# The last group's expert tiles: own banks, threefold buffers, and gate-up of the next tile between this one's steps

**Profile.** How to read it: one execution, slowest core, us unless ns; L and a number is a source line. 1 busy time by engine, 2 the same in 40 slices (tenths; PEclk the granted TensorE clock), 3 DMA queues, 4 the chain that set the end, 5 groups by cost and what they waited for, 6 DMA issues and landing times.

```text
span 4358.2 us, 89597 instructions
## 1 busy us (share of the span) xinstructions
PE 3886.1 (89%) x24432; PEld 2889.3 (66%) x24432; DVE 3288.9 (75%) x4286; ACT 3164.2 (73%) x5570; POOL 2882.9 (66%) x2357
## 2 busy tenths in 40 slices
PE   7888999988999899998999889998999989999764
PEld 4665677765777567766677657775577756776521
DVE  6996499975998669975899749996599866997412
ACT  6995499945998379964899449993599837996310
POOL 5995199933998259961899529993399825997100
PEclk9999899989999899998999899998999989999797
DMA  4111044421443234440344314442144312443053
GB/s 136 53 53 61 31 135 148 149 77 56 149 145 125 64 101 147 148 130 25 128 146 145 109 36 141 145 142 76 61 145 146 127 60 94 150 148 119 24 198 135
DMA packets 181985, 480.58 MB, mean 110 GB/s; under 512 B 23056, under 2 KB 25872, under 8 KB 165264
## 3 DMA queue, kind: packets, MB, share of 16 engines
q1 hardware_dynamic: 169360, 435.86, 30.7%
q0 software_dynamic: 12416, 42.21, 2.9%
HBM read 407.67 MB, written 61.93 MB: 108 GB/s over the span
## 4 chain that ended last, share of the span: by engine, by line
PE 36%; ACT 27%; issue 20%; DVE 9%; POOL 4%; ACTq 1%; DVEq 0%; POOLq 0%; DMA 0%; SPq 0%
ACT v_tok L847 12%; PE ps L454 11%; ACT dA L807 9%; PE ps L488 5%; DVE hs L1139 5%; PE ps L562 4%; POOL hC L1330 4%; PE ps L551 4%; PE ps L471 3%; PE ps L708 3%; PE ps L698 1%; PE ps L463 1%; ACT hT L779 1%; ACT hs L908 1%; PE ps L672 1%
## 5 line engine op out<-in xcount | busy, mean ns | idle before, releaser
L1330 POOL TENSOR_TENSOR hC<-hs,c_bc 128x512 f32<-128x512 f32 x2048 | 2552.7, 1296 | 220.3 <-DVE hs L1139 177.3
L1139 DVE TENSOR_TENSOR_SCAN hs<-dA,ps 128x512 f32<-128x512 f32 x2048 | 2373.7, 1206 | 198.4 <-PE ps L562 155.8
L847 ACT ACTIVATE v_tok<-x1T,b_tok 128x512 f32<-128x512 f32 x2048 | 1403.1, 710 | 60.3 <-PE ps L562 44.6
L807 ACT ACTIVATE dA<-dtT,a_neg 128x508 f32<-128x508 f32 x2048 | 1425.2, 709 | 16.2 <-DVE hs L1139 11.5
L551 PE MATMUL ps<-ident,hC 128*128 128x128 f32 x8192 | 1245.6, 275 | 46.5 <-POOL hC L1330 11.9
L562 PE MATMUL ps<-ident,v_tok 128*128 128x128 f32 x8192 | 1242.6, 274 | 22.8 <-ACT v_tok L847 14.3
L562 PEld LDWEIGHTS ps<-ident,v_tok 128*128 128x128 f32 x8192 | 976.2, 141 | 400.1 <-issue 277.4
L551 PEld LDWEIGHTS ps<-ident,hC 128*128 128x128 f32 x8192 | 943.0, 140 | 120.4 <-POOL hC L1330 115.7
L471 PE MATMUL ps<-w_gu,x2T 128*128 128x512 f32 x1216 | 642.2, 629 | 19.3 <-ACT x2T L784 11.2
L1346 POOL TENSOR_TENSOR v_tok<-alibi,negm 128x2048 f32<-128x2048 f32 x32 | 144.4, 4513 | 414.8 <-DVE hs L1193 346.6
L488 PE MATMUL ps<-w_down,hT 128*128 128x512 f32 x608 | 317.1, 614 | 82.5 <-ACT hT L779 82.4
(11 more groups left out here) (156 smaller groups left out, 3177.3 us busy)
## 6 DMA issues: line engine op xcount, KB each, us to landing
c_bc<-c_dram SPq DMA_DIRECT2D x512, 256.0 KB, 3.3
w_gu<-in_gu SPq DMA_DIRECT2D x128, 1024.0 KB, 7.0
w_down<-in_down SPq DMA_DIRECT2D x128, 512.0 KB, 3.8
xg<-xs_dram SPq DMA_DIRECT2D x120, 260.0 KB, 3.7
ys_dram<-pbc SPq DMA_DIRECT2D x120, 256.0 KB, 3.4
x_raw<-in_x SPq DMA_DIRECT2D x8, 1024.0 KB, 6.3
dA<-in_ctx SPq DMA_DIRECT2D x8, 1024.0 KB, 5.3
uT<-k_one SPq DMA_DIRECT2D x128, 64.0 KB, 2.0
```

The costliest lines, as they stand in the source:

```text
L807: act_fn(dA[:, c, :, 1:P], dtT[:, c, :].rearrange("p (b t) -> p b t", b=GB)[:, :, 1:P], ACT.Exp, scale=a_neg[:, c, bass.ds(n, 1)]).then_in ...
L847: act_fn(v_tok[:, slot, b, :], u_tok[:, b, :], ACT.Copy, scale=b_tok[:, b, bass.ds(n, 1)]).then_inc(v_act, 1)
L1139: v.tensor_tensor_scan(hs[:, c, :], dA[:, c, :, :].rearrange("p b t -> p (b t)"), bank(4 + (DC * j + c) % 3), 0.0, ALU.mult, ALU.add).then ...
L1330: g_.tensor_tensor(hC[:, c, :], hs[:, c, :], c_bc[:, j % AHEAD, :], ALU.mult).then_inc(hc_done, 1)
```

**Old kernel.**

| | before |
| --- | --- |
| median of three runs | 4361.53 us |
| the profiled execution's own time | 4359.92 us |
| its span | 4358.2 us |
| TensorE busy | 3886.1 us (89%) |
| VectorE busy | 3288.9 us (75%) |
| ScalarE busy | 3164.2 us (73%) |
| GpSimd busy | 2882.9 us (66%) |
| TensorE busy from 4150 to 4200 us | 31.96 of 50 us, granted clock 0.98 |
| DMA engines busy in the same 50 us | 0.55, at 203 GB/s |

**Reference program.**

```python
shared = jax.nn.silu(x @ shared_gate_w) * (x @ shared_up_w) @ shared_down_w
logits = x @ router_w
top_val, top_idx = jax.lax.top_k(logits, K)                  # K = 2 of E = 8
probs = jnp.zeros_like(logits).at[jnp.arange(T)[:, None], top_idx].set(jax.nn.sigmoid(top_val))
xin = probs.T[:, :, None] * x[None]
gu = jnp.einsum('etd,edf->etf', xin, gate_up_w)              # D = 512 -> 2 * 256
gate, up = jnp.split(gu, 2, axis=-1)
h = jax.nn.silu(gate) * up
expert_out = jnp.einsum('eti,eid->etd', h, down_w)           # 256 -> D = 512
combined = shared + expert_out.sum(axis=0)
```

**Change tried.** In the last group alone, tile q of a round gets PSUM bank 1 + q for gate-up and bank 5 + q for the down product, bank 0 holds the transposed rows and bank 4 the transposed h. Down weights and results are kept threefold, in buffers that are idle by then (`hs`, `hC`). TensorE runs, for tile t: gate-up of tile t + 1, transpose of h of tile t, transpose of the rows of tile t + 2, down product of tile t. The loads are issued up to three tiles ahead.

```diff
--- before.py
+++ after.py
@@ -142,6 +142,8 @@
         pT = c_bc
         ao_q = pbc
         yo = pbc
+        down_of = [hs[:, 0:2, :], hs[:, 2:4, :], w_down[:, :, :]]
+        yo_of = [pbc[:, :], hC[:, 0, :], hC[:, 1, :]]
         x1 = x1p[:, :, 0:D]
         xT = [x2T[:, :, q * P:(q + 1) * P] for q in range(TPR)]
         rows_of = [x2T, w_gu[:, 2, :, :]]
@@ -219,6 +221,8 @@
         d_ready = sem("d_ready")
         d_taken = sem("d_taken")
         ys_out = sem("ys_out")
+        last_down_in = [sem(f"last_down_in{q}") for q in range(TPR)]
+        last_ys_out = [sem(f"last_ys_out{q}") for q in range(TPR)]
         xg_in = [sem(f"xg_in{q}") for q in range(TPR)]
         xt_ready = sem("xt_ready")
         xT_done = sem("xT_done")
@@ -416,29 +420,43 @@
             t0 = (GROUPS - 1) * (TILES + 1)
             sp.wait_ge(xs_out, 16 * 2 * GB * GROUPS)
             sp.wait_ge(acc_done, 3 * GROUPS)
-            load_rows(0, 0)
+
+            def last_down(q, e):
+
+                sp.dma_start(down_of[q], a["down"][e]).then_inc(last_down_in[q], 16)
+
+            for q in range(TPR):
+                load_rows(q, q)
             e = tile_owner(0)
             load_gu(0, e)
-
-            def tail_tile(r, q, more):
+            last_down(0, e)
+            e = tile_owner(1)
+            last_down(1, e)
+            sp.wait_ge(gu_ready, u0)
+            load_gu(1, e)
+            e = tile_owner(2)
+            load_gu(2, e)
+            sp.wait_ge(d_ready, u0 + 1)
+            last_down(2, e)
+
+            def last_tile(r, q, more):
 
                 tile = r * TPR + q
-                e = tile_owner(tile)
-                sp.wait_ge(d_ready, u0 + tile + 1)
-                load_down(e)
-                if more:
-                    load_rows(tile + 1, (q + 1) % TPR)
-                    e = tile_owner(tile + 1)
-                    sp.wait_ge(gu_ready, u0 + tile)
-                    load_gu((q + 1) % TPR, e)
+                if more:
+                    e = tile_owner(tile + TPR)
+                    sp.wait_ge(gu_ready, u0 + tile + 1)
+                    load_gu(q, e)
+                    sp.wait_ge(d_ready, u0 + tile + 2)
+                    last_down(q, e)
+                    load_rows(tile + TPR, q)
                 sp.wait_ge(d_taken, t0 + tile + 2)
-                sp.dma_start(ys_dram.rearrange("(t p) d -> t p d", p=P)[tile], yo[:, :]).then_inc(ys_out, 16)
+                sp.dma_start(ys_dram.rearrange("(t p) d -> t p d", p=P)[tile], yo_of[q]).then_inc(last_ys_out[q], 16)
 
             with sp.Fori(0, ROUNDS - 1) as r:
                 for q in range(TPR):
-                    tail_tile(r, q, True)
+                    last_tile(r, q, True)
             for q in range(TPR):
-                tail_tile(ROUNDS - 1, q, q < TPR - 1)
+                last_tile(ROUNDS - 1, q, False)
             sp.wait_ge(x_in, 16 * GROUPS)
             sp.wait_ge(ctx_in, 16 * GROUPS)
             sp.wait_ge(mask_in, 16 * GROUPS)
@@ -758,10 +776,47 @@
             pe.wait_ge(acc_done, 3 * GROUPS)
             for s in range(16):
                 shared_slot(GROUPS - 1, s)
-            with pe.Fori(0, ROUNDS) as r:
+
+            G = GROUPS - 1
+            X_BANK, GU_BANK, H_BANK, D_BANK = 0, 1, 4, 5
+
+            def last_x(r, q):
+
+                pe.wait_ge(xg_in[q], 16 * (G * ROUNDS + r + 1))
+                pe.wait_ge(xT_done, G * TILES + r * TPR + q)
+                for c in range(DC):
+                    tr = nc.tensor.transpose(bank(X_BANK)[:, c * P:(c + 1) * P], xg[:, q, c * P:(c + 1) * P], ident[:, :])
+                tr.then_inc(xt_ready, 1)
+
+            def last_gu(r, q):
+
+                pe.wait_ge(xT_done, G * TILES + r * TPR + q + 1)
+                pe.wait_ge(gu_in[q], 16 * (G * (ROUNDS + 1) + r + 2 if q == 1 else G * ROUNDS + r + 1))
+                gu_terms(GU_BANK + q, lambda k: xT[q][:, k, :], q, 0, DC)
+
+            def last_step(r, q, ahead):
+
+                u = G * UNITS + GB + r * TPR + q
+                if ahead >= 1:
+                    last_gu(r + (q + 1) // TPR, (q + 1) % TPR)
+                turn_h(u, H_BANK)
+                if ahead >= 2:
+                    last_x(r + (q + 2) // TPR, (q + 2) % TPR)
+                pe.wait_ge(last_down_in[q], 16 * (r + 1))
+                pe.wait_ge(d_taken, G * (TILES + 1) + r * TPR + q - 1)
+                pe.wait_ge(hT_done, u + 1)
+                for k in range(2):
+                    m = mm(bank(D_BANK + q), hT[:, k, :], down_of[q][:, k, :], start=(k == 0), stop=(k == 1))
+                m.then_inc(d_ready, 1)
+
+            last_x(0, 0)
+            last_x(0, 1)
+            last_gu(0, 0)
+            with pe.Fori(0, ROUNDS - 1) as r:
                 for q in range(TPR):
-                    for s in range(16):
-                        tile_slot(GROUPS - 1, r, q, s)
+                    last_step(r, q, 2)
+            for q in range(TPR):
+                last_step(ROUNDS - 1, q, TPR - 1 - q)
 
 
         @block.scalar
@@ -779,15 +834,15 @@
                 act_fn(hT[:, :, :], bank(k_bank)[:, 0:NI].rearrange("p (k t) -> p k t", k=2),
                        ACT.Copy).then_inc(hT_done, 1)
 
-            def copy_x(t, q):
+            def copy_x(t, q, k_bank):
                 act.wait_ge(xt_ready, t + 1)
-                act_fn(xT[q], bank(7).rearrange("p (k t) -> p k t", k=DC), ACT.Copy).then_inc(xT_done, 1)
+                act_fn(xT[q], bank(k_bank).rearrange("p (k t) -> p k t", k=DC), ACT.Copy).then_inc(xT_done, 1)
 
             def tile_slot(g, r, q, s):
 
                 t, u = g * TILES + r * TPR + q, g * UNITS + GB + r * TPR + q
                 if s == 5:
-                    copy_x(t, q)
+                    copy_x(t, q, 7)
                 if s == 12:
                     act.wait_ge(ph_done, t + 1)
                     tanh(u, 7, p_half[:, 0:1])
@@ -964,10 +1019,25 @@
 
             for s in range(16):
                 shared_slot(GROUPS - 1, s)
-            with act.Fori(0, ROUNDS) as r:
+            G = GROUPS - 1
+
+            def last_step(r, q, more):
+
+                t = G * TILES + r * TPR + q
+                u = G * UNITS + GB + r * TPR + q
+                act.wait_ge(ph_done, t + 1)
+                tanh(u, 1 + q, p_half[:, 0:1])
+                copy_h(u, 4)
+                if more:
+                    copy_x(t + 2, (q + 2) % TPR, 0)
+
+            copy_x(G * TILES, 0, 0)
+            copy_x(G * TILES + 1, 1, 0)
+            with act.Fori(0, ROUNDS - 1) as r:
                 for q in range(TPR):
-                    for s in range(16):
-                        tile_slot(GROUPS - 1, r, q, s)
+                    last_step(r, q, True)
+            for q in range(TPR):
+                last_step(ROUNDS - 1, q, q == 0)
 
 
         @block.vector
@@ -1261,6 +1331,8 @@
             v.memset(mx[:, 0, 13:14], 0.0).then_inc(hc_done, DC)
             v.memset(mx[:, 0, 12:13], 0.0).then_inc(y_added, DC)
             v.memset(mx[:, 0, 11:12], 0.0).then_inc(ys_out, 16)
+            for q in range(TPR):
+                v.memset(mx[:, 1, 4 + q:5 + q], 0.0).then_inc(last_ys_out[q], 16)
             v.memset(xg[:, 0, :], 0.0).then_inc(xg_zero, 1)
             v.memset(v_sb[:, :, :, :], 1.0)
             normed_x(0, 0)
@@ -1276,10 +1348,23 @@
             group(GROUPS - 1, True, more=False)
             for s in range(16):
                 shared_slot(GROUPS - 1, s)
+            G = GROUPS - 1
+
+            def last_step(r, q):
+
+                t = G * TILES + r * TPR + q
+                u = G * UNITS + GB + r * TPR + q
+                dve.wait_ge(p_picked, t + 1)
+                v.tensor_reduce(p_half[:, :], p_own[:, :], AX.X, ALU.add).then_inc(ph_done, 1)
+                dve.wait_ge(ph_done, t + 1)
+                glu(u, 1 + q, p_half[:, 0:1])
+                dve.wait_ge(last_ys_out[q], 16 * (r + 1))
+                dve.wait_ge(d_ready, u + 2)
+                v.tensor_copy(yo_of[q], bank(5 + q)).then_inc(d_taken, 1)
+
             with dve.Fori(0, ROUNDS) as r:
                 for q in range(TPR):
-                    for s in range(16):
-                        tile_slot(GROUPS - 1, r, q, s)
+                    last_step(r, q)
             add_rows(GROUPS - 1)
             norm(4 * GROUPS - 1, acc, acc, out_done)
 
@@ -1376,7 +1461,8 @@
             with pool.Fori(0, ROUNDS) as r:
                 for q in range(TPR):
                     pick_p(GROUPS - 1, r, q)
-            pool.wait_ge(ys_out, 16 * (TILES * GROUPS + 1))
+            for q in range(TPR):
+                pool.wait_ge(last_ys_out[q], 16 * (ROUNDS + 1))
             fetch_rows(GROUPS - 1)
             pool.wait_ge(out_done, GB * GROUPS)
             pool.dma_start(out_g[GROUPS - 1], acc[:, :, :]).then_inc(stored, 16)
```

**Effect.** New time over old: 0.9881, so faster.

| | before | changed |
| --- | --- | --- |
| median | 4360.25 us (4 runs) | 4305.95 us (4 runs, 4304.39 to 4314.12) |
| ratio to the kernel before | | 0.9881, 95% interval 0.9863 to 0.9899 |
| span of the profiled execution | 4358.2 us | 4302.7 us |
| first load of rows issued | 4148.42 | 4144.92 |
| first gate-up of an expert tile starts | 4155.52 | 4152.50 |

The kernel became 54.3 us faster, 1.2%. Of the 55.5 us between the two spans, 52.2 lie between the first load of rows and the end of the last copy (172.8 us before, 120.7 us after). Behind the last copy both kernels take 37 us.

The account below looks back on a forecast made before the run. TensorE was taken to bound the tiles, DMA close behind. Start 4157.0, gate-up 3.7, hole 2, fourteen periods 96.6 and last tile 4 end at 4263 instead of 4321, 58 us earlier: 4304 us, between 4288 and 4326.

Parts of the forecast that it names:

- one serial chain: Last group's fifteen expert tiles: everything shares bank 7, no engine works ahead; 165.7 us in all, 11.0 us a tile.
- TensorE sets the period: Steady tiles of the last group: after the change TensorE's work bounds each tile, period taken as 6.9 us.
- TensorE's own 6.7 us: TensorE's work a tile: 0.44 + 1.96 + 0.63 + 3.70, less drained pipeline ends, plus a short wait for h's copy.
- the second limit, the DMA engines, lies close: Loads and stores of a last-group tile: 2.10 MB take 5.8 us at about 360 GB/s, 6.6 us at 320 GB/s.
- the start costs 1.5 us for two more row loads and 2 us for two down loads: Last group's opening: row loads ahead of the first gate-up weights, about 1.5 us; down loads ahead of the second, about 2.
- TensorE drops to its lower clock for the stretch: Last group without pauses between tiles: about 13 us of matrix work a tile, kernel about 4395 us; chance of slower 0.03.
- The ends: Last transpose, copy, down and copy out take 4 us; gathers, row sums, norm and store behind stay as they are.

**Why the prediction was right, and where one step of it failed.**

**The main cause.** Each tile of the last group was one serial chain, and it was broken up: TensorE's idle time between the first gate-up and the last copy out fell from 56.4 us to 20.8 us, and a tile from 10.57 us at full clock to 7.21 us. The prediction named this mechanism and gave 4304 us; 4305.95 us were measured. Parts were put back one after the other, first the gate-up of the next tile behind the down product (4321.3 us), then the transpose of the rows behind it as well (4347.96 us). By the traces of these kernels, the 52.2 us gained between the first load of rows and the last copy out come apart like this, with fourteen steps from copy to copy in each:

| part | a tile | together |
| --- | --- | --- |
| gate-up of the next tile ahead of h's transpose (put back alone: 8.04 us a tile against 7.21) | 0.83 us | 11.6 us |
| rows' transpose and copy two tiles ahead (put back too: 9.43 against 8.04) | 1.39 us | 19.5 us |
| what is then still different from before, above all own banks, so that the copy out is off the chain (9.43 against 10.57) | 1.14 us | 16.0 us |
| stretches at TensorE's lower clock inside the fourteen steps of before, which the changed kernel lacks but for its last step | | 8.8 us |
| the first result comes later: 19.0 us after the first load of rows, against 15.4 | | -3.7 us |
| sum | | 52.2 us |

The figures a tile are medians of the steps at full clock (for the changed kernel the mean, which is the same), one trace of each kernel. The lines add up because the third is what is left after two parts were undone; it was not run by itself. It fits the 0.94 us for which TensorE waited for the copy out in the kernel before, and the 0.17 us by which the rows' transpose starts ahead of the modelled end of the down product once it need not wait for that copy. The clock's 8.8 us are read from one trace. The last line belongs to the first: with gate-up put back the first result came 15.7 us after the first load, so that gate-up ahead brings some 8 us net here. It would have brought more but for the wait for rows told next: against the 6.17 us a tile that were measured with the rows loaded earlier, 8.04 us are 1.87 us too many. Threefold down weights and results brought nothing: with one buffer of each the kernel took 4304.46 us.

**That TensorE sets the period, with about 6.7 us of its own and 6.9 us taken: this step failed, by 0.3 us a tile and in its cause.** The period was 7.21 us, and neither TensorE's work nor the DMA engines' rate set it, but the moment at which a load of rows was issued. Its rows are transposed two tiles ahead, so the load issued behind the down product of tile t is wanted after one single gate-up: issued at 4164.53 us, landed about 4.1 us later, wanted when h's transpose was over at 4167.5. TensorE waited 15.0 us for rows in twelve tiles. With the rows' load issued 2.8 to 4.4 us earlier, next to the gate-up load, a tile took 6.17 us and the kernel 4293.83 us. So loads "up to three tiles ahead" were true of the buffers and not of the time: what counts is the distance from a load's issue to its first use. The prediction checked this for none of the loads. The page "DMA: Bandwidth & Descriptors" of the Trainium skill has the rule in its section "Rules for kernel authors": issue a DMA early, compute, and wait on its semaphore late. The run with the earlier load agrees with it, 4293.83 us against 4305.95.

**TensorE's own 6.7 us were also too high.** The prediction added the profile's rows, each with its drained end, took the drained ends off and put a wait of the same size for the copy of h back on. That wait did not come in steady tiles, and the drained ends were 0.56 us: back to back the four groups take 6.17 us a tile, since each starts before the modelled end of the one before. So TensorE's work was put 0.5 us too high and the wait for rows, 1.0 us a tile, at nothing. Of the 0.5 us that remain, the 0.2 us that the prediction had added for the near DMA limit covered less than half.

**That the second limit, the DMA engines, lies close: right, but not reached in this change.** At 7.2 us a tile the DMA engines moved 271 to 327 GB/s, busy 0.76 to 0.84. The 360 GB/s taken as the highest rate were not the most they can do: single slices of 3.25 us of the changed kernel moved up to 434 GB/s. At 6.17 us a tile they were busy 0.93 to 0.96 of the time, and rows came late three times. TensorE was then busy 24.49 us of one window of 25 us and 23.54 of the next, at the full clock. A gain much beyond 4294 us would thus need less work of TensorE in a tile, and soon fewer bytes as well; that is read from the windows and was not tried.

**That the start costs 1.5 us for two more row loads and 2 us for two down loads: together twice what was measured.** From the first load of rows to the first gate-up went 7.6 us against 7.1 before, 0.5 us more, and the second gate-up waited 1.2 us for its weights. Even the 7.6 us are no wait for weights in this trace: TensorE was held up by the product ahead, at its lower clock:

```profile
4147.01 3.63 PE L506 MATMUL ps<-w_down,hT 128*128 128x512 f32 x4 [0.47 <-ACT hT L834]
```

In the kernel with the earlier rows' load that product took 1.98 us, and the first gate-up waited for its weights until 7.4 us after the first load. What the fill costs as a whole, 3.7 us on the first result, is chiefly the second gate-up, which now runs ahead of the first down product; the prediction had that in its sum.

**"TensorE drops to its lower clock for the stretch" (the way to a slower kernel): the opposite came.** From 4175 to 4250 us the changed kernel was granted 1.00, that is 2.4 GHz, though TensorE waited 1.1 to 1.7 us in each tile. The lower clock, 1.2 GHz, showed more where TensorE stood idle for longer in a tile: it cost 8.8 us in the kernel before, idle for some 3.8 us of 10.57, and with gate-up and the rows' transposes put back, idle for some 2.9 us of 9.43, the down product of every second tile took 3.61 us instead of 1.96. The page "TensorE: Matmul & The Clock Gate" of the Trainium skill says, in the section "What's actually happening", that the throttled state is the default and activity releases it. The direction agrees with these rows, and it speaks against a rival in which denser work lowers the clock on one core.

**The ends.** What the prediction left as it was, the gathers, the norm and the store, did stay, at 37 us. For what follows the last but one down product (the last tile's transpose, copy, down product and copy out) it set 4 us, and it took 8.3: with no gate-up left to cover it, TensorE waited 2.46 us for the last gating, and its lower clock cost 2.0 us.

**That 4304 came within 2 us of 4305.95 is in part luck.** The prediction took 58 us off; between the first load of rows and the last copy out 52.2 us were gained, since the thirteen periods from the second gate-up to the last took 93.6 us instead of 89.7, what follows 14.6 instead of 10.9, and the start cost 1.8 us less than forecast. But the two profiled executions also differ by 3.5 us ahead of the change, in code that is the same, and the medians by 54.3 us in all. That part of the closeness the prediction could not know.

**What to carry to other kernels.**

A serial chain over one bank is priced by its idle gaps, one by one, each with what it waits for; the parts that remove them can be undone one after the other, and what remains is held against the gap that it should fill (here 1.14 us against 0.94 and a pipelined end). For each load that is moved "ahead", write down when it is issued, when it lands and when it is first read in the new order: working ahead on the consumer eats the lead that more buffers seem to give. Back-to-back matmul groups are to be added without their drained ends, and then the DMA rate at the new period is to be looked at. The first and the last tile are priced by themselves, since nothing covers their waits.

**What the runs showed of the hardware that was not expected.**

In the kernel with gate-up and the rows' transposes both put back behind the down product, the granted clock fell and rose in step with the tiles: down products of 1.96 and about 3.6 us by turns, through all fourteen steps of its one trace (granted 0.62 from 4199.5 to 4204 us, 1.00 from 4205 to 4213.5). So a change of 1.4 us a tile on the chain, 19.5 us in fourteen steps, cost about 27 us (4347.96 against 4321.3 us). TensorE waited less in a tile there (1.65, 0.56 and 0.69 to 0.77 us) than in the kernel before (1.65, 0.56, 0.94 and 0.69 us), which had three such stretches in fifteen tiles. So the sum of the waits in a tile does not tell by itself how often the clock falls; what does was not settled here.
